# Slot records of 16 bytes and one index into destination and source rows for layer 1

## The chip, the cores and the metric

The kernel runs on one core of a Trainium2 chip. The metric is the device time of one execution in microseconds; the kernel before takes 3144.66 us, the median of three runs (3142.26 to 3145.16). A core has five engines with a queue each: TensorE (PE), VectorE (DVE), ScalarE (ACT), GpSimd (POOL) and SyncE (SP). SP and ACT issue plain DMAs; every gather or scatter by an index is issued by GpSimd. What follows counts the RGCN layers from 0, as the code does; the "layer 1" of the title is layer 0 here.

## The reference

There are 100,000 nodes with 64 features, 25,000 edges (`src`, `dst` sorted, a type out of 50). First a GIN-like layer runs over all nodes: neighbour sum, two 64x64 products with ReLU, batch norm over all nodes, ReLU and residual. Then comes a layer norm, then three relational layers, and a second layer norm:

```python
def _rgcn_layer(x, src, dst, etype, w_rel, w_root, bias):
    seg = dst * R + etype
    s = segment_sum(x[src], seg).reshape(n, R, d)
    cnt = segment_sum(ones, seg).reshape(n, R, 1)
    s = s / maximum(cnt, 1.0)                 # mean over the edges of one (dst, type)
    agg = einsum(s, w_rel)                    # each type's own weights, summed over types
    return agg + x @ w_root + bias
x = layernorm(x + gnn(x))
x = layernorm(x + rgcn3(relu(rgcn2(relu(rgcn1(x))))))
```

A node without an incoming edge gets no relational term: for it the three layers are a chain of products with `w_root` alone ("dense"). Only nodes that are the destination of some edge need more.

## The kernel before

Edges lie as 128 partitions x 200 columns (`TE`), in 25 groups (`GE`) of 8 columns; 128x8 rows of 64 features make one tile of 128x512. The relational product sorts the edges by type into 28,672 *slots* (`NS` = 128x224), in 28 groups (`GS`) of 128x8; 64 slots share one type's weights, and some slots stay empty. `addr_i` holds the slot of each edge.

1. *Sort and statistics* (`stat_step`). GpSimd gathers `x[dst]` and `x[src]` for all edges (L1383, 2 x 200 gathers of 128 rows). PE, ACT and DVE run the first layer's products over 148 tiles for the batch norm's mean and variance (L705 on DVE takes one statistic per tile). Meanwhile DVE builds a table, node to its position among the destinations (0: none). SP stores gathered rows and copies each slot tile's weights (`copy_weights`, L1160).
2. *Lookups* (`look_up`, L1391). For each edge GpSimd reads the table at the source node into the record `rec` = (edge number + 1, position of the source among the destinations or 0, key). The code issues all 200 before the first scatter (`LEAD = GE`).
3. *Early nodes, then the edge phase* (`edge`, L877). Per group g, DVE makes the layer-normed rows of the destinations (`vr`, stored by SP in `dst_rows0`) and of the sources. The source rows go to a tile `wide` of 8 x 68 floats, and L889 adds the record behind each row. GpSimd then scatters the 128x8 wide rows of 272 bytes to their slots (`to_slots`, L1399); the ring has four wide tiles. `slot_rows0` was zeroed at the start by 28 stores on SP (L1131), so that empty slots read as zeros.
4. *Rest of the nodes and run counts.* SP waits for all scatters and loads all of `slot_rows0` in four parts (L1221); DVE copies the records out (L925) and computes `lidx` and `row_i` (L932 to L935). PE turns the keys, they are shifted by one through DRAM (L1227, L1229), and scans give the number of edges of each (dst, type) run (`inv`). Then the tiles for layer 0's products are cleared (`slots_made`).
5. *Layers 0, 1, 2.* Slot part: for each of 28 groups GpSimd fetches the slot rows with 8 gathers, PE turns them (L1869), multiplies with the tile's weights (L1885), and DVE scales by `inv` (`mean`, L989). In layer 0, SP first loads the slot tile of source rows (L1237), and GpSimd overwrites, by `lidx` with a bounds check that skips the others, the rows whose source is itself a destination, since `dst_rows0` holds the corrected rows (L1440). In layers 1 and 2 all rows come by `row_i` from `rows1` and `rows2` (L1447), which hold destination rows first and slot rows behind them. Sum part: 25 chunks of 8 gathers from `msg_rows` (L1458), summed along runs on DVE. One dense tile is mixed into each step.
6. *End.* 25 groups are normed and scattered to the output (L1472).

The order on each engine is written out by hand; semaphores are waited for in queue order, so what stands behind a wait on an engine waits too. In the edge phase SP's order per group is the loads for group g+2, the store of the destination rows, and a few weight copies. GpSimd's order is gathers, lookups, scatters, layer 0's fetches.

Of the kernel before, what the change touches and what calls it, by code (L numbers as in the profile page):

```python
# [33 lines left out]
L = 3  # L34
P = 128
T = 8
# [16 lines left out]
WD = D + REC  # L53
# [37 lines left out]
LEAD = GE  # L91
QUART = TS // 4
# [60 lines left out]
def build(nc, x, src, dst, etype, W1, b1, W2, b2, gamma, beta, eps, w0_rel, w0_root, b0, w1_rel,  # L153
          w1_root, c1, w2_rel, w2_root, c2, out):
    ctx = ExitStack()
    with ctx:
# [12 lines left out]
        rows_of = [None] + [dram(f"rows{l}", (EP + NS, D)) for l in (1, 2)]  # L169
        dst_rows = [dram("dst_rows0", (EP, D))] + [rows_of[l][0:EP, :] for l in (1, 2)]  # L170
        node_hid = dram("node_hid", (GD * P, W))
        dst_hid = dram("dst_hid", (GE * P, W))
        padded_slots = dram("slot_rows0", (NS + PADS, WD))
        slot_rows = [padded_slots[0:NS, :]] + [rows_of[l][EP:EP + NS, :] for l in (1, 2)]
# [22 lines left out]
        zeros = sb("zeros", [P, T * WD])  # L197
# [83 lines left out]
        wide_flat = [sb(f"wide{h}", [P, T * WD]) for h in range(RING)]  # L281
        wide = [w[:, :].rearrange("p (t w) -> p t w", w=WD) for w in wide_flat]
# [7 lines left out]
        slot_rec = sb("slot_rec", [P, TS, 3])  # L290
        qidx = sb("qidx", [P, TS], I32)
        lidx = sb("lidx", [P, TS], I32)
        own_row = sb("own_row", [P, TS])
        row_i = sb("row_i", [P, TS], I32)
# [13 lines left out]
        rec_in = [agg[:, h * QUART * WD:(h + 1) * QUART * WD] for h in (0, 1, 2, 0)]  # L308
# [19 lines left out]
        def slot_view(l, g):  # L328
            return slot_rows[l].rearrange("(p t) w -> p t w", p=P)[:, g * T:(g + 1) * T, 0:D]

        def slot_tile(b):
            return wide_flat[b][:, 0:W].rearrange("p (t d) -> p t d", d=D)

        def record_view(g):
            return slot_rows[0].rearrange("(p t) w -> p (t w)", p=P)[:, bass.ds(g * T * WD, T * WD)]

# [32 lines left out]
        for u in range(U):  # L369
            plan[f"loaded{u}"] = [("early", 32 * uses("early", u)), ("edge", 16 * uses("edge", u) * (1 + is_dst(u))), ("dense", 32 * uses("dense", u)),  # L370
                                  ("mix", 32 * uses("mix", u))]
            plan[f"stored{u}"] = [("early", 16 * uses("early", u)), ("edge", 16 * uses("edge", u) * is_dst(u)), ("dense", 16 * uses("dense", u))]
# [42 lines left out]
        tab_out, looked = sem("table_stored"), sem("table_read")  # L415
        hid_out = [sem(f"hidden_stored{u}") for u in range(SU)]
        src_turned, src_copied, src_hid, src_relu = (sem("src_" + k) for k in ("turned", "copied", "hidden", "relu"))
        wide_ready = sem("wide_filled")
        scaled = sem("rows_scaled")
        scales = [0]  # L420
        wide_out = [sem(f"wide_scattered{h}") for h in range(RING)]
        s_rin = [sem(f"records_loaded{h}") for h in range(4)]
        s_key = sem("keys_moved")
        s_std = sem("y_std")
        slot_loaded = [sem(f"slot_loaded{h}") for h in range(RING)]
# [54 lines left out]
        def _(dve):  # L480
# [241 lines left out]
            def table():  # L722
                n = BLOCKS
                cums, marks = [wide_flat[h][0:n, 0:W] for h in range(2)], [wide_flat[2 + h][0:n, 0:W] for h in range(2)]
# [141 lines left out]
            def sum_x(stage, i, us):  # L866

                for u, p in us:
                    if stage in FIRST:
                        dve.wait_ge(S["v2_ready"], free("v2_ready", stage, i, u))  # L870
                    elif is_dst(u):
                        dve.wait_ge(S[f"stored{u}"], at(f"stored{u}", stage, 16 * (i + 1)))
# [4 lines left out]
            def edge(g):  # L877
                d, s, b = 2 * g, 2 * g + 1, g % RING
# [33 lines left out]
            dve.wait_ge(tab_out, 16 * 2)  # L912
            for g in range(GE):
                edge(g)
            for u in (0, 2):
                dve.wait_ge(S[f"stored{u}"], at(f"stored{u}", "edge", 16 + 16 * uses("edge", u)))
# [1063 lines left out]
```

## Time and profile before

| | |
|---|---|
| time, median of 3 | 3144.66 us |
| profiled execution: span from first to last instruction | 4131.7 us (no other time of that execution is listed) |
| busy: PE / DVE / ACT / POOL | 43% / 46% / 17% / 55% of the span |
| GpSimd's indirect DMAs | 2,272 of its 2,316 instructions, and 2 more for an open row |
| lookups | 746 to 1004 us |
| edge phase | 1199 to 1561 us |
| layer 0's slot part, from PE's first to GpSimd's last | 1643 to 1986 us |

One execution was profiled; times in its rows are microseconds from its first instruction. The trace is longer than a timed run, so durations in it are not durations of a timed run one to one. "Idle before it <- X" names what the engine's wait ended on; "remote" and "another core or an unknown queue" mean that the profile could not name it. "issue" is time in which the engine waited for nothing that the profile shows.

### The profile page before, as it was taken

How to read it: one execution, taken by the hardware profiler on the slowest of the kernel's cores; microseconds unless marked ns; L12 is line 12 of the kernel's file. 1: busy time of each engine (PE TensorE's matmuls, PEld its weight loads, DVE VectorE, ACT ScalarE, POOL GpSimd, SP SyncE). 2: the span in 40 equal slices, each digit the busy share in tenths (PEclk: the TensorE clock that was granted, in tenths of full speed). 3: DMA queues.
4: the chain of work that ended last, by engine and by line, in shares of the span. 5: the costliest groups of instructions: out<-in, count | busy, mean ns of one | idle time of the engine just before them, and what ended most of it. 6: DMA issues, size and time to landing. Idle time of an engine off the chain costs nothing.

```text
span 4131.7 us, 31938 instructions
## 1 busy us (share of the span) xinstructions
PE 1787.5 (43%) x7446; PEld 1192.1 (29%) x7551; DVE 1889.9 (46%) x6823; ACT 695.3 (17%) x1433; POOL 2262.4 (55%) x2316
## 2 busy tenths in 40 slices
PE   0156766322854441454434345543445667244000
PEld 0022323100433331343323234432334445133000
DVE  8433444110665553233445524444654667365532
ACT  0012222100411110122211112221112223011000
POOL 7755444775015554655556366655645553655576
PEclk9778887655976665777767767776766788577555
DMA  6355656211633335544422234542323444221110
GB/s 174 90 142 164 181 168 182 78 27 30 205 107 111 111 104 178 136 137 116 120 61 71 64 97 137 150 114 60 83 66 102 125 126 121 46 51 47 55 44 25
DMA packets 373593, 434.33 MB, mean 105 GB/s; under 512 B 114806, under 2 KB 215677, under 8 KB 372765
## 3 DMA queue, kind: packets, MB, share of 16 engines
q1 hardware_dynamic: 253792, 285.63, 23.6%
q0 software_dynamic: 72960, 61.83, 7.6%
q10 hardware_dynamic: 46652, 84.82, 6.5%
q8 instruction: 62, 1.02, 0.1%
q14 instruction: 127, 1.03, 0.1%
HBM read 284.70 MB, written 198.23 MB: 117 GB/s over the span
## 4 chain that ended last, share of the span: by engine, by line
another core or an unknown queue 31%; DVE 18%; PE 18%; issue 17%; ACT 7%; POOL 7%; DMA 1%; ACTq 1%; POOLq 0%; SPq 0%; DVEq 0%
POOL out_dram L1472 5%; DVE st L833 3%; PE bank L1736 3%; PE bank L1720 3%; PE bank L1885 3%; DVE vr L1005 3%; PE bank L1729 2%; ACT aT L1514 2%; PE bank L1798 2%; PE bank L1740 1%; DVE vr L858 1%; DVE vr L874 1%; PE bank L1712 1%; POOL gath L1458 1%
## 5 line engine op out<-in xcount | busy, mean ns | idle before, releaser
L1458 POOL DMA_INDIRECT gath<-msg_rows,addr_i x600 | 582.4, 971 | 445.5 <-issue 248.9
L1447 POOL DMA_INDIRECT wide<-rows,row_i x448 | 436.5, 974 | 280.4 <-issue 127.1
L1399 POOL DMA_INDIRECT slot_rows<-wide,addr_i x200 | 197.4, 987 | 369.0 <-DVE wide L889 312.5
L705 DVE BATCH_NORM_STATS2 ybn<-bank 128x6 f32<-128x512 f32 x148 | 103.2, 697 | 582.7 <-remote 296.8
L1440 POOL DMA_INDIRECT wide<-dst_rows,lidx x224 | 227.0, 1014 | 188.3 <-DMA wide<-slot_rows 93.3
L1736 PE MATMUL bank<-xT,w 128*128 128x512 f32 (+1 forms) x296 | 198.3, 758 | 286.0 <-issue 174.1
L1798 PE MATMUL bank<-aT,root 128*128 128x512 f32 x196 | 143.4, 823 | 405.8 <-ACT aT L1620 314.2
L1472 POOL DMA_INDIRECT out_dram<-vr,last_i x200 | 206.4, 1032 | 114.0 <-issue 60.7
L1712 PE MATMUL bank<-ident,vr 128*128 128x128 f32 (+1 forms) x392 | 84.5, 354 | 400.2 <-DVE vr L861 319.0
L1729 PE MATMUL bank<-aT,w 128*128 128x512 f32 (+1 forms) x296 | 182.7, 703 | 171.5 <-ACT aT L1514 95.7
L874 DVE SCALAR_TENSOR_TENSOR vr<-bank,xr 128x512 f32<-128x512 f32 x148 | 101.8, 688 | 285.7 <-remote 201.8
L1492 ACT ACTIVATE lns<-lns,const 128x8 f32<-128x8 f32 (+1 forms) x267 | 79.5, 298 | 898.7 <-DVE lns L844 704.7
L1391 POOL DMA_INDIRECT rec<-node_table,srci x200 | 193.2, 966 | 65.3 <-issue 65.3
L989 DVE TENSOR_TENSOR ring_d<-bank,inv 128x256 f32<-128x256 f32 x168 | 68.2, 421 | 342.5 <-remote 212.1
L1005 DVE SCALAR_TENSOR_TENSOR vr<-vr,keep,gath 128x64 f32<-128x64 f32 x597 | 169.9, 285 | 77.3 <-DVE vr L1005 31.6
L1885 PE MATMUL bank<-rel_w,aT 128*128 128x128 f32 (+1 forms) x672 | 170.6, 346 | 73.6 <-ACT xT L1586 63.4
L833 DVE BATCH_NORM_STATS2 st<-vr 128x6 f32<-128x64 f32 x1384 | 191.9, 213 | 5.2
L1712 PEld LDWEIGHTS bank<-ident,vr 128*128 128x128 f32 (+1 forms) x392 | 56.6, 178 | 421.8 <-DVE vr L861 336.9
L1620 ACT ACTIVATE aT<-bank,rootb 128x512 f32<-128x512 f32 x94 | 64.6, 687 | 653.5 <-remote 424.8
L1383 POOL DMA_INDIRECT gath<-in_x_dram,srci x104 | 101.0, 971 | 134.3 <-DVE agg L717 87.3
L1885 PEld LDWEIGHTS bank<-rel_w,aT 128*128 128x128 f32 x672 | 153.2, 260 | 65.5 <-ACT xT L1586 55.1
L1736 PEld LDWEIGHTS bank<-xT,w 128*128 128x128 f32 x296 | 57.3, 222 | 396.4 <-issue 231.9
(289 smaller groups left out, 4638.5 us busy)
## 6 DMA issues: line engine op xcount, KB each, us to landing
tile_w<-rel_all SPq DMA_DIRECT2D x448, 96.0 KB
rel_w<-tile_w SPq DMA_DIRECT2D x168, 256.0 KB
xr<-in_x_dram SPq DMA_DIRECT2D x101, 256.0 KB
node_hid<-aT ACTq DMA_DIRECT2D x97, 256.0 KB
xr<-node_hid SPq DMA_DIRECT2D x94, 256.0 KB
out_dram<-orow SPq DMA_DIRECT2D x94, 256.0 KB
msg_rows<-ring_d SPq DMA_DIRECT2D x84, 256.0 KB
rows<-ring_s ACTq DMA_DIRECT2D x56, 256.0 KB
```

Of the source, the lines that this page charges most:

```text
L833: ins = dve.bn_stats(stats_[0:p, u * T + j, :], buf[u][0:p, j * D:(j + 1) * D])
L1005: ins = stt(sums[:, row], prev, keep[:, g * T + t:g * T + t + 1], rows[:, row], ALU.mult, ALU.add)
L1391: pool.indirect_dma_start(out=rec[:, t, 1:2], out_offset=None, in_=node_table[:, :], in_offset=bass.IndirectOffsetOnAxis(ap=srci[:, t:t + ...
L1399: pool.indirect_dma_start(out=padded_slots[:, :], out_offset=bass.IndirectOffsetOnAxis(ap=addr_i[:, g * T + k:g * T + k + 1], axis=0), in_ ...
L1440: pool.indirect_dma_start(out=wide_flat[b][:, k * D:(k + 1) * D], out_offset=None, in_=dst_rows[0][:, :], in_offset=bass.IndirectOffsetOnA ...
L1447: pool.indirect_dma_start(out=wide_flat[b][:, k * D:(k + 1) * D], out_offset=None, in_=rows_of[l][:, :], in_offset=bass.IndirectOffsetOnAx ...
L1458: pool.indirect_dma_start(out=gath[b][:, k * D:(k + 1) * D], out_offset=None, in_=padded_msgs[:, :], in_offset=bass.IndirectOffsetOnAxis(a ...
L1472: pool.indirect_dma_start(out=out[:, :], out_offset=bass.IndirectOffsetOnAxis(ap=last_i[:, g * T + k:g * T + k + 1], axis=0), in_=vr[u][:, ...
L1729: mm(bank[2 * u][:, 0:w], w2[:, :], aT[u][:, 0:w], start=True, stop=True).then_inc(st_y, 1)
L1736: mm(bank[2 * u + 1][:, 0:w], w1[:, :], xT[u][:, 0:w], start=True, stop=True).then_inc(st_hid, 1)
L1798: mm(bank[2 * u + 1][:, 0:4 * p], root[1][:, :], aT[u][:, 0:4 * p], start=True, stop=True).then_inc(S["r1_ready"], 1)
L1885: ins = mm(bank[6 + h][:, (k % HT) * 2 * D:(k % HT) * 2 * D + wide_to], slots_t[n % 2][k % 2][:, (k // 2) * P:(k // 2 + 1) * P], w_ring[n ...
```

## The change

- The slot record gets a DRAM tensor of its own, `slot_records`, of 16 bytes a slot: (edge + 1, position, key, 0). It is zeroed by two stores. The source's row is no longer scattered.
- GpSimd looks up two groups ahead and scatters the records of a group as soon as its lookups have landed (`looked[g % 4]`), so lookups and scatters alternate by groups, without a wait for the edge phase. It then loads all records into `slot_rec` with one DMA on its own queue (`s_rin`).
- In the edge phase the source rows are normed in place in `vr`, and SP stores them, linearly, behind the destination rows in `rows0` (2 x 25,600 rows).
- Ahead of edge group 20 (`INDEX_STEP`), DVE waits for the records and computes `row_i` as before and `first_i`, the index into `rows0`: the destination row where the source is a destination, else the edge's own source row, else (empty slot) some valid row, another one for each slot.
- Layer 0 fetches by `first_i`, all 128 rows, without a bounds check and without slot tiles; its loop is now that of layers 1 and 2. PE's turning of the keys waits for `s_rin` and for the rest of the nodes.

```diff
+            for h in range(2):
+                sp.dma_start(record_view()[:, h * HALF * REC:(h + 1) * HALF * REC], zeros[:, :]).then_inc(s_zero, 16)
-            with sp.Fori(0, GS) as g:
-                sp.dma_start(record_view(g), zeros[:, 0:T * WD]).then_inc(s_zero, 16)
...
             def store_edge(g):
-                u = 2 * g % U
-                sp.wait_ge(S["x1_ready"], at("x1_ready", "edge", 2 * g + 1))
-                sp.dma_start(edge_rows(dst_rows[0], g), vr[u][:, :]).then_inc(S[f"stored{u}"], 16)
+                for n, rows in ((2 * g, dst_rows[0]), (2 * g + 1, src_rows)):
+                    u = n % U
+                    sp.wait_ge(S["x1_ready"], at("x1_ready", "edge", n + 1))
+                    sp.dma_start(edge_rows(rows, g), vr[u][:, :]).then_inc(S[f"stored{u}"], 16)
...
-                if g >= RING:
-                    dve.wait_ge(wide_out[b], 16 * T * nth_use(g - RING, RING))
-                norm_rows("edge", *at_s, vr, st, lns, lnb, LN1, wide[b][:, :, 0:D])
-                dve.wait_ge(looked, 16 * TE)
-                dve.tensor_copy(wide[b][:, :, D:WD], rec[:, g * T:(g + 1) * T, :]).then_inc(wide_ready, 1)
+                norm_rows("edge", *at_s, vr, st, lns, lnb, LN1)
+
+            def slot_indices():
+                dve.wait_ge(s_rin, 16)
+                e1, pos = slot_rec[:, :, 0], slot_rec[:, :, 1]
+                step(stt(inv[:, :], pos, 0.0, own_row[:, :], ALU.is_equal, ALU.mult))
+                step(stt(row_i[:, :], pos, -1.0, inv[:, :], ALU.add, ALU.add))
+                step(ts(inv[:, :], e1, 0.0, None, ALU.is_equal))
+                step(stt(tmps[:, :], own_row[:, :], -float(2 * EP), inv[:, :], ALU.add, ALU.mult))
+                step(stt(inv[:, :], e1, float(EP), tmps[:, :], ALU.add, ALU.add))
+                step(stt(inv[:, :], pos, 0.0, inv[:, :], ALU.is_equal, ALU.mult))
+                step(stt(first_i[:, :], pos, -1.0, inv[:, :], ALU.add, ALU.add), "indices_ready")
...
             for g in range(GE):
+                if g == INDEX_STEP:
+                    slot_indices()
                 edge(g)
...
-            for h in range(4):
-                dve.wait_ge(s_rin[h], 16)
-                ins = dve.tensor_copy(slot_rec[:, h * QUART:(h + 1) * QUART, :],
-                                      rec_in[h].rearrange("p (t w) -> p t w", w=WD)[:, :, D:D + 3])
...
             def to_slots(g):
-                b = g % RING
-                pool.wait_ge(wide_ready, g + 1)
-                for k in range(T):
+                for t in range(g * T, (g + 1) * T):
                     pool.indirect_dma_start(
-                        out=padded_slots[:, :],
...
-                        in_=wide[b][:, k, :], in_offset=None).then_inc(wide_out[b], 16)
+                        out=slot_records[:, :],
+                        out_offset=bass.IndirectOffsetOnAxis(ap=addr_i[:, t:t + 1], axis=0),
+                        in_=rec[:, t, :], in_offset=None).then_inc(rec_out, 16)
...
-            for g in range(LEAD):
+            for g in range(2):
                 look_up(g)
-            pool.wait_ge(s_zero, 16 * (2 + GS))
             for g in range(GE):
+                pool.wait_ge(looked[g % 4], 16 * T * nth_use(g, 4))
                 to_slots(g)
-                if g + LEAD < GE:
-                    look_up(g + LEAD)
...
+                if g + 2 < GE:
+                    look_up(g + 2)
+            pool.wait_ge(rec_out, 16 * TE)
+            pool.dma_start(slot_rec[:, :, :].rearrange("p t w -> p (t w)"), record_view()).then_inc(s_rin, 16)
             pool.wait_ge(s_dve, DV["indices_ready"])
...
-                    if l == 0:
-                        pool.wait_ge(slot_loaded[b], 16 * nth_use(n, RING))
...
+                    index = row_i if l else first_i
+                    if n >= RING:
                         pool.wait_ge(s_turned, n - RING + 1)
```

## Rows read from the trace of the kernel before

**Rows 1.** The page: the span, and busy time, share and instructions of each engine.
```profile
span 4131.7 us, 31938 instructions
PE 1787.5 (43%) x7446; PEld 1192.1 (29%) x7551; DVE 1889.9 (46%) x6823; ACT 695.3 (17%) x1433; POOL 2262.4 (55%) x2316
```

**Rows 2.** GpSimd's waits, whole span: line and releaser: us in total, times, longest.
```profile
POOL slot_rows L1399 <- DVE wide L889: 312.5, 15, 208.1
...
POOL wide L1440 <- DMA wide<-slot_rows: 93.3, 12, 25.1
```

**Rows 3.** GpSimd's operations by line: ns min/median/max, first and last start.
```profile
L1391 POOL DMA_INDIRECT rec<-node_table,srci x200: 940/944/1471, 746.3 to 1003.3; - x100
...
L1399 POOL DMA_INDIRECT slot_rows<-wide,addr_i x200: 954/958/1339, 1212.6 to 1569.9; - x100
...
L1440 POOL DMA_INDIRECT wide<-dst_rows,lidx x224: 991/997/1473, 1597.1 to 1985.2; - x112
...
L1447 POOL DMA_INDIRECT wide<-rows,row_i x448: 938/944/1482, 2368.6 to 3457.5; - x150
```

**Rows 4.** Timeline of GpSimd during the lookups: start, us, what, idle before it.
```profile
748.76 0.94 POOL L1391 DMA_INDIRECT rec<-node_table,srci  x1 [0.30 <-issue]
```

**Rows 5.** DVE's statistics (L705) in stretches 0:746, 746:1005, 1005:1035, 1035:1151, columns as rows 3.
```profile
L705 DVE BATCH_NORM_STATS2 ybn<-bank x94: 691/699/701, 178.1 to 741.4; 128x6 f32<-128x512 f32 x94
...
L705 DVE BATCH_NORM_STATS2 ybn<-bank x12: 515/699/700, 747.8 to 993.2; 128x6 f32<-128x512 f32 x11, 128x6 f32<-128x336 f32 x1
...
L705 DVE BATCH_NORM_STATS2 ybn<-bank x2: 698/699/700, 1015.7 to 1030.6; 128x6 f32<-128x512 f32 x2
...
L705 DVE BATCH_NORM_STATS2 ybn<-bank x40: 690/699/700, 1036.2 to 1150.2; 128x6 f32<-128x512 f32 x40
```

**Rows 6.** Stretches: length, PE, PEld, DVE, ACT, POOL busy, PEclk, DMA share, GB/s.
```profile
746.00:1004.00 258.00, 56.04 (x94) 21.29 (x92) 23.48 (x55) 15.60 (x23) 192.74 (x200) 0.52 0.13 33
1036.00:1150.00 114.00, 97.15 (x311) 45.94 (x309) 76.54 (x130) 47.53 (x78) 0.00 (x0) 0.98 0.67 201
...
1211.00:1562.00 351.00, 151.79 (x553) 110.25 (x561) 201.75 (x890) 44.19 (x95) 190.71 (x193) 0.61 0.34 107
```

**Rows 7.** Timeline of SP and GpSimd in the first 125 us, columns as rows 4.
```profile
43.69 22.20 SPq L1131 DMA_DIRECT2D slot_rows<-zeros  x28
...
120.47 1.82 SPq L1146 DMA_DIRECT2D dst_x<-gath  x4
...
106.26 1.91 POOL L1383 DMA_INDIRECT xT<-in_x_dram,dclamp  x1 [0.30 <-issue]
...
122.77 0.94 POOL L1383 DMA_INDIRECT gath<-in_x_dram,dclamp  x1 [5.61 <-DMA dst_x<-gath]
```

**Rows 8.** Timeline between the edge phase and layer 0, all engines.
```profile
1584.14 0.52 DVE L925 COPY slot_rec<-agg 128x168 f32<-128x168 f32 x2
...
1594.02 0.25 DVE L925 COPY slot_rec<-agg 128x168 f32<-128x168 f32 x1 [4.91 <-DMA agg<-slot_rows]
...
1596.47 0.45 DVE L935 SCALAR_TENSOR_TENSOR row_i<-slot_rec,inv 128x224 int32<-128x224 f32 x1
...
1597.10 1.04 POOL L1440 DMA_INDIRECT wide<-dst_rows,lidx  x1 [26.23 <-DVE row_i L935]
...
1642.94 1.08 PE L1869 MATMUL bank<-ident,wide 128*128 128x128 f32 x4 [4.92 <-DVE xT L977]
```

**Rows 9.** Edge phase on DVE: its first operation, the record copies by line, the second copy.
```profile
1198.58 0.68 DVE L874 SCALAR_TENSOR_TENSOR vr<-bank,xr 128x512 f32<-128x512 f32 x1
...
L889 DVE COPY wide<-rec x25: 172/174/176, 1211.5 to 1560.6; 128x32 f32<-128x32 f32 x25
...
1221.14 0.17 DVE L889 COPY wide<-rec 128x32 f32<-128x32 f32 x1
```

**Rows 10.** DVE's means (L989), two a slot group: layer 0; layer 1 without its first group.
```profile
L989 DVE TENSOR_TENSOR ring_d<-bank,inv x56: 414/424/426, 1648.1 to 2009.5; 128x256 f32<-128x256 f32 x56
...
L989 DVE TENSOR_TENSOR ring_d<-bank,inv x54: 411/424/426, 2434.3 to 2725.1; 128x256 f32<-128x256 f32 x54
```

More of the change, by code:

```diff
@@ L52 @@
 REC = 4
-WD = D + REC
 BIG = 1 << 23
@@ L90 @@
 EARLY_STEPS = 45
-LEAD = GE
-QUART = TS // 4
+INDEX_STEP = 20
 HOT_STEPS = 75
@@ L168, in build @@
         dst_x = dram("dst_x", (EP, D))
-        rows_of = [None] + [dram(f"rows{l}", (EP + NS, D)) for l in (1, 2)]
-        dst_rows = [dram("dst_rows0", (EP, D))] + [rows_of[l][0:EP, :] for l in (1, 2)]
+        rows_of = [dram("rows0", (2 * EP, D))] + [dram(f"rows{l}", (EP + NS, D)) for l in (1, 2)]
+        dst_rows = [rows_of[l][0:EP, :] for l in range(L)]
+        src_rows = rows_of[0][EP:2 * EP, :]
         node_hid = dram("node_hid", (GD * P, W))
         dst_hid = dram("dst_hid", (GE * P, W))
-        padded_slots = dram("slot_rows0", (NS + PADS, WD))
-        slot_rows = [padded_slots[0:NS, :]] + [rows_of[l][EP:EP + NS, :] for l in (1, 2)]
+        slot_records = dram("slot_records", (NS + PADS, REC))
         padded_msgs = dram("msg_rows", (NS + PADS, D))
@@ L280, in build @@
         ring_d = [sb(f"ring_d{h}", [P, W]) for h in range(2)]
-        wide_flat = [sb(f"wide{h}", [P, T * WD]) for h in range(RING)]
-        wide = [w[:, :].rearrange("p (t w) -> p t w", w=WD) for w in wide_flat]
+        wide = [sb(f"wide{h}", [P, W]) for h in range(RING)]
         gath = [sb(f"gath{h}", [P, W]) for h in range(RING)]
@@ L723, in table @@
                 n = BLOCKS
-                cums, marks = [wide_flat[h][0:n, 0:W] for h in range(2)], [wide_flat[2 + h][0:n, 0:W] for h in range(2)]
+                cums, marks = [wide[h][0:n, 0:W] for h in range(2)], [wide[2 + h][0:n, 0:W] for h in range(2)]
                 dve.wait_ge(hot_used, TE)
@@ L910, in _ @@
             rounds(dve, EARLY, U, lambda i, us: dense("early", i, us))
-            dve.wait_ge(tab_out, 16 * 2)
             for g in range(GE):
+                if g == INDEX_STEP:
+                    slot_indices()
                 edge(g)
-            for u in (0, 2):
+            for u in range(U):
                 dve.wait_ge(S[f"stored{u}"], at(f"stored{u}", "edge", 16 + 16 * uses("edge", u)))
@@ L1213, in _ @@
             load_nodes("dense", *dense_rounds[0])
-            for b in range(RING):
-                sp.wait_ge(wide_out[b], 16 * T * per_buffer(GE, RING, b))
-            sv = slot_rows[0].rearrange("(p t) w -> p (t w)", p=P)
-            for h in range(4):
-                if h == 3:
-                    sp.wait_ge(s_dve, DV["quarter_read"])
-                sp.dma_start(rec_in[h], sv[:, h * QUART * WD:(h + 1) * QUART * WD]).then_inc(s_rin[h], 16)
             def shift_keys():
@@ L1436, in _ @@
                     b = n % RING
[L1437 to L1444 removed]
+                    index = row_i if l else first_i
+                    if n >= RING:
                         pool.wait_ge(s_turned, n - RING + 1)
[L1446 to L1449 removed]
+                    for k in range(T):
+                        pool.indirect_dma_start(
+                            out=wide[b][:, k * D:(k + 1) * D], out_offset=None, in_=rows_of[l][:, :],
+                            in_offset=bass.IndirectOffsetOnAxis(ap=index[:, j * T + k:j * T + k + 1], axis=0)).then_inc(fetched[b], 16)
                 for h in range(2):
@@ L1533, in _ @@
                     for h in range(2):
-                        act.dma_start(tv[:, h * W:(h + 1) * W], wide_flat[h][0:BLOCKS, 0:W]).then_inc(tab_out, 16)
+                        act.dma_start(tv[:, h * W:(h + 1) * W], wide[h][0:BLOCKS, 0:W]).then_inc(tab_out, 16)
             act.wait_ge(s_dve, DV["y_var"])
@@ L1756, in _ @@
             pe.wait_ge(s_dve, DV["table_counted"])
-            done(mm(bank[6][0:BLOCKS, 0:1], before[0:BLOCKS, 0:BLOCKS], wide_flat[1][0:BLOCKS, W - 1:W], start=True, stop=True))
+            done(mm(bank[6][0:BLOCKS, 0:1], before[0:BLOCKS, 0:BLOCKS], wide[1][0:BLOCKS, W - 1:W], start=True, stop=True))
             for k in range(TABLE_STEP, FREE_STEPS):
```

69 lines of the change are left out of this document (20 added, 49 removed).

## Prediction

> **What bounds the kernel now.** I read the page's totals first [rows 1]: no engine is busy for more than 55% of the span and GpSimd leads, so the question is what GpSimd waits for. The list of GpSimd's waits [rows 2] names two long ones that this change touches: 312.5 us for the wide rows before the record scatters (208.1 in one piece) and 93.3 us for slot tiles in layer 0. Next the groups by line [rows 3]: a gather, lookup or scatter costs 0.94 to 1.00 us whatever it moves, and with the gap of 0.30 that the timeline shows between two [rows 4] one comes every 1.25 us (1.26 for the 272-byte scatter). There are 200+200 gathers, 200 lookups, 200 scatters, 672 slot gathers, 600 message gathers and 200 writes: 2,272, which at 1.249 make 2,838 us.
>
> The profiled execution is the slow one: its span is 4131.7 us (no time around it is listed) against a median of 3144.66, a ratio of 0.761. 2,838 fits into 3,144 with 306 left over for GpSimd's waits and its other work; in the trace 1,294 are left over. So much of the waiting seen here is probably shorter in a timed run, and which part decides this prediction. The main suspect shows in the statistics stage. While GpSimd runs the 200 lookups without a pause (746 to 1004), DVE gets one batch of statistics per 22.3 us (12 from 747.8 to 993.2); afterwards 40 follow at 2.92 us [rows 5]. In the same two stretches PE is busy 22% and 85%, at granted clocks of 0.52 (near the 1.2 GHz level) and 0.98 (near 2.4) [rows 6]. Other engines' signals seem held up while GpSimd issues without a break; I call that the hold-up.
>
> **The change, part by part.** All terms are in trace time first.
>
> Start. SP's 28 zero stores of 272 KB occupy 22.2 us of its queue; two smaller ones remain, so every later SP step comes up to 22.2 x 26/28 = 20.6 us earlier. The store that frees GpSimd's ring at 120.5 is one of them; GpSimd waited 5.6 us for it, until 122.8, and its gathers before that had been stretched to 1.9 us at worst by the traffic [rows 7]. Bounds 0 and -20.6; I take -12, as the gathers must first be done and later waits can eat a part.
>
> Lookups and scatters. The 200 scatters stay, lose nothing but the 14 ns between 0.958 and 0.944 at best (3 us in all), and now run between the lookups: one run of 400 x 1.25 = 500 us. It starts at 746 - 12 = 734 and ends at 1234. A group's lookup is 8 scatters (10 us) old when its scatter waits for it, so the added wait costs nothing unless landings exceed 10 us; behind it would stand the rest of the run. The record load, one 0.46 MB transfer now on GpSimd's own queue, replaces four on SP of 7.8 MB, which are the larger part of the 26.2 us for which GpSimd waited after its last scatter [rows 8]; with the last scatter's landing I take 9 us (bounds 3 and 26). Records are in at 1243.
>
> Edge phase. DVE loses its 0.17 us copy and its waits for the lookups and the ring. The first two groups came 9.6 us apart; over all 25 it was 349.1/24 = 14.5 [rows 9]. Freed I take 9.6. SP's queue gets 25 more 256 KB stores and a wait for the source rows, behind which stand the tile copies and the loads for group g+3; these are needed two groups (19 us) later, so the shift of about 4 us is covered; without that cover it would be up to 4 us x 25. New is a wait on DVE: ahead of edge group 20 it waits for the records. Behind it stand five edge groups, the rest of the nodes, the run counts and so everything in layer 0. Its seven operations on 128x224 cost up to 0.45 us each [rows 8], 3.2 in all, against the four copies and six operations that go.
>
> Edge end to layer 0. Before, the last edge rows were ready at 1560.6, GpSimd's first slot gather came at 1597.1 and PE's first slot transposes at 1642.9, 82 us after the edge end [rows 8, 9]. The remaining nodes now start at once and only the 10 us spent for the record loads (1584 to 1594) go: 72 us. GpSimd starts about 5 us after the edge end (its last stores) and is stopped by its ring of four after 32 gathers, 40 us, so PE is what layer 0 waits for.
>
> Layer 0's slots. SP's 28 tile loads and the wait for them go; every gather drops its bounds check (0.997 to 0.944, as in layers 1 and 2: 12 us over 224) but fetches all 128 rows instead of those with an entry. Layer 1 is exactly this form. From mean to mean layer 0 takes 361.4 us for 55 intervals, layer 1 290.8 for 53, which is 302 for 55 [rows 10]: -59. Bounds -12 (the bounds check alone, if the tile waits hid behind PE) and -93 (all of the waits in rows 2).
>
> **The sum, with the hold-up left out of both kernels.** By 746, 94 of 148 statistics are done [rows 5]; 54 at 2.92 end at 904, and the edge phase starts 48 us after them (1150.2 to 1198.6 in the trace [rows 5, 9]), at 952. Before: the lookups end at 1004, the first edge copy waits for them, and 25 groups of 8 x 1.263 = 10.1 us end at 1257; then 26.2 to the gathers and 45.8 to PE's first slots: 1329. After: group 20 is reached at 952 + 192 = 1144 and waits for the records until 1243, 3 us of indices, 5 x 9.6 = 48, then 72: 1366. So layer 0 starts 37 us later, with the 12 us from the start already in, and its slots give back 59: -22 us of trace. Whether that counts at 0.761 or in full gives -17 to -22; I take -20. Forecast 3144.66 - 20 = **3125 us**. Its own range: with layer 0 at -12 the sum is +25, at 0.761 3164; with -93 and the records 6 us earlier it is -62, in full 3083. A shorter distance between GpSimd's operations (1.10 us, say, which lies between the 0.94 of the operation alone and 1.249) ends 400 of them 60 us sooner, but before it ends the lookups 30 and the edge phase (then 9.6 a group) 13 sooner: -17 more, 3066.
>
> **Rivals.**
> 1. *The hold-up lengthens with the run: slower.* If timed runs have the hold-up too, 232 us more of GpSimd's run hold back the statistics. 94 + 12 are done by 993.2 and the next comes at 1015.7, the one after at 1030.6 [rows 5], so the hold-up outlasted the run's end (1004) by some 18 us. With the run ending at 1234, 10.6 more follow that next one until 1252 at 22.3 us, the other 30.4 at 2.92 end at 1341, and the edge phase starts at 1389 instead of 1199. It is then free of scatters: 240 + 3 + 72 puts PE's first slots at 1704, 61 later than 1643. For: rows 5 and 6, and that in the edge phase too groups alternate between quick and slow with the scatters. Against: the 987 us by which timed runs are shorter. It decides once layer 0 gives back less than 61; with half of its 59 (-30) it is +31 x 0.761 = +24: 3168. Chance 0.21.
> 2. *GpSimd's idle window is real and nothing is held up further: large gain.* The edge phase starts at 1199 as now, the records are in at 1243, before group 20, the edge ends at 1199 + 243 = 1442 and PE's first slots are at 1514, 129 earlier; with layer 0 -188, times 0.761 -143: 3002. For: the 208.1 us wait in rows 2. Against: rows 5, where the statistics' delay goes with that run. Chance 0.13.
> 3. *It shifts without effect.* Layer 0 waits for PE, not for tiles (its -12 bound), the start's 12 us vanish in later waits, and the later records cancel a shortened edge phase: 3144. Chance 0.13.
> 4. *Scatters slowed by a busy DVE: slower.* They move from beside a DVE that is busy 202 of 351 us to one that is busy 76.5 of 114 [rows 6]. Were GpSimd stopped for that share, they would grow by 251 x 0.67 = 168 us, all of it in front of group 20: 3125 + 168 = 3293. Against: 0.958 us per scatter beside that DVE, 0.944 per lookup beside one busy 23 of 258 us [rows 3, 6]. Chance 0.03. The Trainium skill (SBUF — State Buffer, "SBUF: two separate sides") has such a rule: VectorE in a two-port mode locks GpSimd out, so that it can't write the descriptors of its own DMAs; the trace has 14 ns to show for it.
>
> **How the numbers follow.** Forecast 0.50, rivals 0.21, 0.13, 0.13 and 0.03. About 0.2% (6 us) is what a measurement of this kernel tells from no change. Of the forecast's half, 0.43 is faster by more, 0.05 within, 0.02 slower; of rival 3, 0.02 and 0.10 and 0.01; rival 2 is faster, rivals 1 and 4 slower, but for 0.02 of rival 1 each that ends faster or within. Together 0.60, 0.17, 0.23. The range 3040 to 3170 leaves out most of rival 2 (0.10) and of the slower tail (0.10).
>
> **What would show it.** In the changed trace: lookups and scatters as one run from about 734 to 1234 or longer; statistics either paced at 22 us to its end (the hold-up lengthens) or not; a wait of DVE for the records ahead of the slot indices, zero in the trace if the hold-up is there; edge groups near 9.6 us; no GpSimd wait for slot tiles, and layer 0's means at layer 1's distance. An edge phase that starts where it did, with a quiet GpSimd beside it, would make the forecast too small a gain; a layer 0 no shorter than 350 us would make it too large.

## The result and the profile after

The changed kernel takes 3155.58 us (median of 5 runs, 3151.45 to 3157.97) against 3142.26 for the kernel before beside it: a ratio of 1.0041, 95% interval 1.0029 to 1.0054. It is 13 us slower, where 20 us faster was forecast. Run again with other kernels, on another occasion, it gave 1.0044 (1.0029 to 1.0058).

The trace behind rows 1 to 10 was of an execution that ran 31% longer than any timed one. The kernel before, profiled a second time, has a span of 3141.4 us, and all comparisons below are with that second trace. The page of it, span and busy time (columns as [rows 1]), and then the page of the changed kernel:

```profile
span 3141.4 us, 32043 instructions
PE 1607.3 (51%) x7551; PEld 1092.2 (35%) x7551; DVE 1890.4 (60%) x6823; ACT 694.4 (22%) x1433; POOL 2304.1 (73%) x2316
```
```profile
span 3154.3 us, 31538 instructions
PE 1582.4 (50%) x7446; PEld 1088.5 (35%) x7551; DVE 1886.4 (60%) x6795; ACT 694.1 (22%) x1433; POOL 2293.0 (73%) x2317
```

The same program takes 990 us less than in [rows 1]; GpSimd's share is 73% and not 55%. The page of the first trace had one more sign: it puts 31% of the chain that ended last down to "another core or an unknown queue", in a kernel on one core, and the page of the second names none. With the 0.30 between two operations it has hardly a pause. So the time is read as a ledger of GpSimd: its operations by line, and its waits. First the kernel before (second trace), operations by line (columns as [rows 3]; for L1440 and L1458 the view by groups: busy, mean ns, idle time before them and what ended it):

```profile
L1391 POOL DMA_INDIRECT rec<-node_table,srci x200: 938/944/1443, 548.3 to 810.2; - x100
...
L1399 POOL DMA_INDIRECT slot_rows<-wide,addr_i x200: 954/958/1435, 813.6 to 1078.3; - x100
...
L1440 POOL DMA_INDIRECT wide<-dst_rows,lidx x224 | 231.2, 1032 | 105.8 <-issue 67.6 <-DVE row_i L935 26.4 <-DMA wide<-slot_rows 11.7
...
L1458 POOL DMA_INDIRECT gath<-msg_rows,addr_i x600 | 594.3, 990 | 218.8 <-issue 208.4 <-DMA msg_rows<-ring_d 10.4
```

The same of the changed kernel (lookups L1368, scatters L1374, layer 0's gathers L1416, message gathers L1427):

```profile
L1368 POOL DMA_INDIRECT rec<-node_table,srci x200: 940/944/1397, 545.9 to 1045.7; - x100
...
L1374 POOL DMA_INDIRECT slot_records<-rec,addr_i x200: 954/959/1447, 567.3 to 1066.0; - x100
...
L1416 POOL DMA_INDIRECT wide<-rows,first_i x224 | 220.4, 984 | 136.0 <-issue 67.4 <-DMA rows<-vr 60.4 <-PE bank L1839 8.2
...
L1427 POOL DMA_INDIRECT gath<-msg_rows,addr_i x600 | 598.4, 997 | 220.9 <-issue 210.9 <-DMA msg_rows<-ring_d 10.0
```

The waits that were long in [rows 2] are gone from the kernel before: 312.5 us before the scatters is now 2.4, and 93.3 for slot tiles is 11.7. The ledger, in us from the first instruction ("index last" is the first experiment below):

| GpSimd | before | changed | difference | index last |
|---|---|---|---|---|
| first lookup | 548.3 | 545.9 | -2.4 | 546.1 |
| end of the last scatter | 1079.3 | 1067.0 | | 1070.0 |
| lookups and scatters take | 531.0 | 521.1 | -9.9 | 523.9 |
| layer 0's first gather | 1105.7 | 1129.4 | | 1078.8 |
| wait for it | 26.4 | 62.4 | +36.0 | 8.8 |
| first message gather | 1426.6 | 1435.4 | | 1377.8 |
| layer 0's slots take | 320.9 | 306.0 | -14.9 | 299.0 |
| from there to the last write | 1703.7 | 1707.8 | +4.1 | 1702.1 |

The differences add up to +12.9 us, which is what was measured. One entry is on the wrong side, the wait for layer 0's first gather. The changed kernel's timeline around it (start, us, idle time before it and what ended it):

```profile
1066.00 0.96 POOL L1374 DMA_INDIRECT slot_records<-rec,addr_i  x1 [0.30 <-issue]
1068.38 0.60 POOL L1390 DMA_DIRECT2D slot_rec<-slot_records  x1 [1.42 <-DMA slot_records<-rec,addr_i]
...
1072.18 0.55 DVE L881 SCALAR_TENSOR_TENSOR inv<-slot_rec,own_row 128x224 f32<-128x224 f32 x1 [140.37 <-DMA slot_rec<-slot_records]
...
1129.39 0.99 POOL L1416 DMA_INDIRECT wide<-rows,first_i  x1 [60.42 <-DMA rows<-vr]
...
1175.84 1.09 PE L1839 MATMUL bank<-ident,wide 128*128 128x128 f32 x4 [3.52 <-DVE xT L965]
```

DVE stands ahead of edge group 20 from 932 to 1072, as the records are not there. In that time the core is all but empty apart from GpSimd (stretches, columns as [rows 6]):

```profile
932.00:1072.00 140.00, 4.22 (x21) 3.93 (x22) 0.00 (x0) 0.40 (x1) 103.02 (x108) 0.51 0.05 8
```

Once the records are in, it is the other way round: five edge groups that could have been done in those 140 us are done now, and GpSimd waits for the last one's source rows to be stored. The records would have been enough for the indices at 1076. The kernel before had its 26.4 us at this place (second trace, timeline): its four record copies waited 4.2 to 5.5 us each for a part of the 7.8 MB, then the indices followed.

```profile
1097.97 0.25 DVE L925 COPY slot_rec<-agg 128x168 f32<-128x168 f32 x1 [4.21 <-DMA agg<-slot_rows]
...
1102.62 0.25 DVE L925 COPY slot_rec<-agg 128x168 f32<-128x168 f32 x1 [4.40 <-DMA agg<-slot_rows]
...
1105.07 0.45 DVE L935 SCALAR_TENSOR_TENSOR row_i<-slot_rec,inv 128x224 int32<-128x224 f32 x1
...
1105.70 1.04 POOL L1440 DMA_INDIRECT wide<-dst_rows,lidx  x1 [26.44 <-DVE row_i L935]
```

### The profile page after: what moved, and what is told of

Read it like the earlier page. It is cut to its first block and busy times, and to the rows that moved or that the text cites. A ratio compares the mean times of both kernels' runs of the same rounds, so it can differ in the third digit from the quotient of the medians.

```text
span 3154.3 us, 31538 instructions
## 1 busy us (share of the span) xinstructions
PE 1582.4 (50%) x7446; PEld 1088.5 (35%) x7551; DVE 1886.4 (60%) x6795; ACT 694.1 (22%) x1433; POOL 2293.0 (73%) x2317
## 3 DMA queue, kind: packets, MB, share of 16 engines
q8 instruction: 62, 1.02, 0.1%
q14 instruction: 124, 1.02, 0.1%
## 5 line engine op out<-in xcount | busy, mean ns | idle before, releaser
L1427 POOL DMA_INDIRECT gath<-msg_rows,addr_i x600 | 598.4, 997 | 220.9 <-issue 210.9
L1416 POOL DMA_INDIRECT wide<-rows,row_i x448 | 446.8, 997 | 138.7 <-issue 135.9
L1416 POOL DMA_INDIRECT wide<-rows,first_i x224 | 220.4, 984 | 136.0 <-issue 67.4
L1374 POOL DMA_INDIRECT slot_records<-rec,addr_i x200 | 200.6, 1003 | 61.0 <-issue 61.0
L1368 POOL DMA_INDIRECT rec<-node_table,srci x200 | 198.8, 994 | 60.9 <-issue 60.9
L1698 PE MATMUL bank<-aT,w 128*128 128x512 f32 (+1 forms) x296 | 160.5, 624 | 24.8 <-ACT aT L1483 24.5
L1855 PE MATMUL bank<-rel_w,aT 128*128 128x128 f32 (+1 forms) x672 | 151.6, 313 | 31.2 <-ACT xT L1555 29.7
L1705 PE MATMUL bank<-xT,w 128*128 128x512 f32 (+1 forms) x296 | 161.1, 626 | 2.1 <-ACT xT L1489 2.1
L1792 PE MATMUL bank<-xT,w 128*128 128x512 f32 x50 | 42.4, 942 | 219.5 <-ACT xT L1536 219.5
L1855 PE MATMUL bank<-rel_w,xT 128*128 128x128 f32 (+1 forms) x672 | 149.3, 309 | 0.0
L1839 PE MATMUL bank<-ident,wide 128*128 128x128 f32 x336 | 60.3, 308 | 170.5 <-DMA wide<-rows,row_i 106.8
L1687 PE MATMUL bank<-bias,pick 128*128 128x512 bf16 (+1 forms) x236 | 116.3, 493 | 56.4 <-DMA xr<-in_x_dram 20.7
L1855 PEld LDWEIGHTS bank<-rel_w,aT 128*128 128x128 f32 x672 | 133.3, 228 | 21.2 <-ACT xT L1555 13.4
```

The source lines that it names most:

```text
L1368: pool.indirect_dma_start(out=rec[:, t, 1:2], out_offset=None, in_=node_table[:, :], in_offset=bass.IndirectOffsetOnAxis(ap=srci[:, t:t + ...
L1374: pool.indirect_dma_start(out=slot_records[:, :], out_offset=bass.IndirectOffsetOnAxis(ap=addr_i[:, t:t + 1], axis=0), in_=rec[:, t, :], i ...
L1416: pool.indirect_dma_start(out=wide[b][:, k * D:(k + 1) * D], out_offset=None, in_=rows_of[l][:, :], in_offset=bass.IndirectOffsetOnAxis(ap ...
L1427: pool.indirect_dma_start(out=gath[b][:, k * D:(k + 1) * D], out_offset=None, in_=padded_msgs[:, :], in_offset=bass.IndirectOffsetOnAxis(a ...
L1687: mm(dest[0:p, :], pick3[:, 0:p], bias[:, :], start=True, stop=False, skip_group_check=True)
L1698: mm(bank[2 * u][:, 0:w], w2[:, :], aT[u][:, 0:w], start=True, stop=True).then_inc(st_y, 1)
```

## The experiments

Medians taken on different occasions are compared by their ratio to the kernel before, run beside them each time.

**The kernel before, profiled once more.** No edit.

> The kernel before, unchanged, profiled once more. The trace on which the forecast rests has a span of 4131.7 us against 3143 in timed runs; the changed kernel's has 3154.3. Theory A (that trace was of a disturbed execution): the span is near 3141, GpSimd's operations follow each other at 1.25 us with no pause between its last gather and its last record scatter, the statistics are not held up beside the lookups (more than 50 of them done in that time, not 12), and layer 0's first gather comes about 40 us earlier than in the changed kernel (1129.4), near 1090, with a slot part some 25 us longer. Rival B (the hold-up belongs to the kernel before): the span is again over 4000 or the statistics again come at 22 us.

Measured: span 3141.4, one time of 3143.13. Layer 0's first gather is at 1105.7, not 1090, so 23.7 us ahead of the changed kernel's. The statistics beside the lookups (L705 in the stretch 548 to 812; columns as [rows 5]):

```profile
L705 DVE BATCH_NORM_STATS2 ybn<-bank x34: 690/699/700, 549.1 to 643.7; 128x6 f32<-128x512 f32 x34
```

34 came in 95 us, one per 2.87 us, beside a GpSimd that issued lookups without a pause; that was all that was left of the 148, fewer than the 50 expected. In [rows 5] it was one per 22.3 us. The hold-up belongs to the execution that was profiled first, not to the kernel. What held that one up stays open: no second trace shows it.

**The index operations last.** On DVE alone:

```diff
             for g in range(GE):
-                if g == INDEX_STEP:
-                    slot_indices()
                 edge(g)
...
             dense("dense", *dense_rounds[0])
+            slot_indices()
```

> The changed kernel with DVE's wait for the records and the seven index operations moved from ahead of edge group 20 to behind the edge phase and the first round of the remaining nodes. Theory A (five edge groups stand behind the wait, while the records come at 1072 whatever DVE does): GpSimd starts layer 0 at about 1077 instead of 1129.4, the time falls by 45 to 53 us to 3102 to 3110, under the kernel before. Rival B (layer 0 is set by the run counts and PE, the wait is harmless): the same within 6 us, 3150 to 3160. Rival C (the 46 us from GpSimd's first gather to PE's first slots stay, and the ring of four stops GpSimd): about half, 3125 to 3135.

Measured: 3091.34, ratio 0.9849 (0.9835 to 0.9863): 47 us faster than the kernel before and 60 faster than the changed one, some 10 more than expected. GpSimd and PE at the place (timeline):

```profile
1069.06 0.96 POOL L1373 DMA_INDIRECT slot_records<-rec,addr_i  x1 [0.30 <-issue]
1071.46 0.60 POOL L1389 DMA_DIRECT2D slot_rec<-slot_records  x1 [1.44 <-DMA slot_records<-rec,addr_i]
1078.82 0.99 POOL L1415 DMA_INDIRECT wide<-rows,first_i  x1 [6.77 <-DVE first_i L888]
...
1099.68 1.09 PE L1838 MATMUL bank<-ident,wide 128*128 128x128 f32 x4 [3.52 <-DVE xT L964]
```

The first gather comes 50.6 us sooner. PE follows it after 21 us instead of 46, as the first round of the remaining nodes is done too, so GpSimd's ring of four no longer stops it: layer 0 takes 7 us less (the 8.2 us on PE in the changed kernel's L1416 row). That was not expected, and neither was that the rest takes 5.7 us less (1702.1 against 1707.8), but in the traces of all these runs that part lies anywhere between 1702 and 1712. With the wait out of the way, all that the change meant to save is there: 50.4 us by the ledger (-2.2 at the start, -7.1 in lookups and scatters, -17.6 in the wait, -21.9 in layer 0, -1.6 in the rest).

**The index operations earlier.** `INDEX_STEP = 10` instead of 20.

> The changed kernel with DVE's wait for the records ahead of edge group 10 instead of 20. Theory A: ten more edge groups at 10.4 us stand behind the wait, layer 0 starts at about 1233, the time is 3155 + 104 = 3260 (3245 to 3270). Rival B (the wait is harmless, the records come early enough): 3150 to 3160.

Measured: 3248.58, ratio 1.0351 (1.0336 to 1.0366), 97 us over the changed kernel or 9.7 for each group moved behind the wait. The two waits (line and releaser: us in total, times, longest) are 100 us longer than in the changed kernel, where they are 140.4 and 60.4:

```profile
DVE inv L881 <- DMA slot_rec<-slot_records: 240.2, 1, 240.2
...
POOL wide L1416 <- DMA rows<-vr: 161.8, 1, 161.8
```

So the price of the wait is the number of edge groups behind it times 10 us, and at 20 it still costs 50.

**The 28 zero stores put back.**

```diff
+            with sp.Fori(0, GS) as g:
+                sp.dma_start(unused_flat[:, bass.ds(g * T * 68, T * 68)], zeros[:, :]).then_inc(s_zero, 16)
...
-            pool.wait_ge(s_zero, 16 * 4)
+            pool.wait_ge(s_zero, 16 * (4 + GS))
```

> The changed kernel with the 28 zero stores of 272 KB at the start put back, to a tensor that nothing reads, GpSimd's lookups waiting for them as its scatters did before. The forecast had 12 us for them (bounds 0 and 20.6). If the start counts in full on a GpSimd that never pauses: 3155 + 12 = 3168 (up to 3176). Rival: the gathers' own rate sets the start and the stores lie beside it: 3150 to 3160.

Measured: 3157.12, ratio 1.0059 (1.0047 to 1.0071): 0.0018 over the changed kernel, some 6 us, with intervals that overlap. The trace shows what there is: one wait of 4.9 us for the store of gathered rows, and a first lookup at 550.5 instead of 545.9.

```profile
POOL gath L1364 <- DMA dst_x<-gath: 4.9, 1, 4.9
```

That is the rival's 3150 to 3160: about 5 us, not 12.

**All lookups first**, on top of index last:

```diff
-            for g in range(2):
+            for g in range(GE):
                 look_up(g)
             for g in range(GE):
                 pool.wait_ge(looked[g % 4], 16 * T * nth_use(g, 4))
                 to_slots(g)
-                if g + 2 < GE:
-                    look_up(g + 2)
```

> On top of the changed kernel with the index operations last (3091): GpSimd issues all 200 lookups and then the 200 record scatters, as the kernel before did, instead of weaving them by groups. Theory A (GpSimd has no pause between its first lookup and its last scatter in either order): same, 3085 to 3097. Rival B (weaving pays, since scatters and lookups side by side keep more transfers in flight): over 6 us slower, 3097 to 3110.

Measured: 3096.58, ratio 0.9853 (0.9835 to 0.9871) against 0.9849: the same. GpSimd's idle time before the scatters is the plain gap, but for one piece of 3.2 us. By itself weaving is worth nothing that these times tell.

**Scatters that wait for the edge phase**, on top of index last, with the lookups woven:

```diff
                 pool.wait_ge(looked[g % 4], 16 * T * nth_use(g, 4))
+                pool.wait_ge(S["x1_ready"], at("x1_ready", "edge", 2 * g + 2))
                 to_slots(g)
```

> On top of the changed kernel with the index operations last (3091): each group's record scatters wait again for that group's edge rows, as they did before the change. In the kernel before the edge phase was started at 698 and its first copy waited 67 us for the lookups, so the edge phase is the earlier of the two. Theory A (that wait was no cost in a timed run, so taking it away gained nothing): same, 3085 to 3097, GpSimd idle for under 5 us between 546 and its last scatter. Rival B (the edge phase does hold the scatters back, the first groups above all): 3100 to 3140.

Measured: 3258.5, ratio 1.0369 (1.0352 to 1.0386), 163 us slower. The expectation overlooked that weaving brings the first scatter forward from 811 to 567, where no edge row exists yet:

```profile
737.77 1.00 POOL L1373 DMA_INDIRECT slot_records<-rec,addr_i  x1 [170.47 <-DVE vr L852]
```

So this run could not tell what the wait costs in the old order; the next one does.

**Both halves of the old order**, on top of index last: all lookups first, and the wait above.

> On top of the changed kernel with the index operations last (3091 to 3096): both halves of the old order at once, all 200 lookups first and each group's scatters waiting for that group's edge rows. The run with the wait alone took 163 us more, as its first scatter was due at 567 and waited 170.5 us for an edge phase that begins at 690. With the lookups in front the first scatter is due at about 811, when the edge phase is already done with a dozen groups. Theory A (only weaving makes the wait cost anything, so in the old order the decoupling was worth nothing): same as the kernel without either, 3088 to 3100, no idle time of GpSimd over 5 us before the first scatter. Rival B (the wait costs by itself): over 3110.

Measured: 3100.8, ratio 0.9863 (0.9844 to 0.9881), which overlaps index last (0.9835 to 0.9863) and all lookups first (0.9835 to 0.9871). GpSimd's waits before its scatters:

```profile
POOL slot_records L1373 <- issue: 63.6, 200, 3.0
```

So with the lookups in front the edge phase is ahead of the scatters anyhow. From the first lookup to the last scatter the traces have 526.3 us here, 525.0 with all lookups first and 523.9 in index last. Weaving and decoupling together gain 2.4 us by the traces and nothing that the times tell, and weaving needs the decoupling.

**A bounds check in layer 0**, on top of index last (all indices lie inside it):

```diff
-                            in_offset=bass.IndirectOffsetOnAxis(ap=index[:, j * T + k:j * T + k + 1], axis=0)).then_inc(fetched[b], 16)
+                            in_offset=bass.IndirectOffsetOnAxis(ap=index[:, j * T + k:j * T + k + 1], axis=0),
+                            **({} if l else dict(bounds_check=2 * EP - 1, oob_is_err=False))).then_inc(fetched[b], 16)
```

> On top of the changed kernel with the index operations last (3091): layer 0's 224 gathers get a bounds check back (all their indices are inside it, so the same rows are fetched). Theory A (GpSimd sets the pace in layer 0, each gather costs 0.997 instead of 0.944): 224 x 0.053 = 12 us slower, 3099 to 3107. Rival B (PE or the landings pace layer 0): under 4 us slower, 3088 to 3095.

Measured: 3107.28, ratio 0.9883 (0.9866 to 0.9899): 0.0034 or 11 us over index last, as 224 x 0.05 says; the traces have 306.5 against 299.0 us from layer 0's first gather to the first message gather, 7.5 of it. Layer 0's gathers have a median of 1.000 instead of 0.944:

```profile
L1415 POOL DMA_INDIRECT wide<-rows,first_i x224: 992/1000/1393, 1079.3 to 1373.6; - x112
```

**100 more lookups**, on top of index last, into a tile that nothing reads:

```diff
+                    if k % 2:
+                        pool.indirect_dma_start(
+                            out=again[:, t:t + 1], out_offset=None, in_=node_table[:, :],
+                            in_offset=bass.IndirectOffsetOnAxis(ap=srci[:, t:t + 1], axis=0)).then_inc(again_in, 16)
...
+            pool.wait_ge(again_in, 8 * TE)
```

> On top of the changed kernel with the index operations last (3091): 100 more lookups into a tile that nothing reads, woven among the others. Theory A (one operation of GpSimd is 1.249 us of the time, and a timed run has the distance that the trace has): 125 us slower, 3210 to 3222. Rival B (a timed run has a shorter distance, 1.10 as the forecast allowed): 110 or less, under 3203. Rival C (GpSimd has slack there): under 60, 3091 to 3150.

Measured: 3225.22, ratio 1.0262 (1.0245 to 1.0279): 0.0413 or 130 us over index last, 1.30 for each and not 1.25. The trace has 98.4 us busy and 30.5 idle for the hundred, so a timed run has the trace's distance and GpSimd has no slack there:

```profile
L1373 POOL DMA_INDIRECT again<-node_table,srci x100 | 98.4, 984 | 30.5 <-issue 30.5
```

**The index operations right behind the edge groups**, ahead of the first round of the remaining nodes, and **the changed kernel once more** beside it:

```diff
             for g in range(GE):
-                if g == INDEX_STEP:
-                    slot_indices()
                 edge(g)
+            slot_indices()
```

> The changed kernel with the wait and the index operations behind the 25 edge groups but ahead of the first round of the remaining nodes. Theory A: GpSimd starts layer 0 at about 1079 all the same, but PE's first slots come some 46 us after that, as in the changed kernel (1129.4 to 1175.8), so GpSimd's ring of four (40 us) stops it for about 8 us: 8 to 12 us slower than with the index operations behind that round, 3099 to 3108. Rival B (GpSimd's start is all that counts): 3088 to 3096. Rival C (PE's start is all that counts): 3113 to 3120.

> The changed kernel itself, beside the other two on the same chip, as their base: 1.0041 times the kernel before, 3150 to 3160. From its trace: a wait of about 62 us between GpSimd's last scatter and layer 0's first gather.

Measured: 3101.18, ratio 0.9869 (0.9844 to 0.9893), not told apart from index last; the changed kernel 3158.28, ratio 1.0044 (1.0029 to 1.0058), with its wait of 60.3 us for the source rows. The time lies in theory A's range, but that is no support for it, as the stall that it expected is not there: PE's first slots come at 1118.45, 39 us behind GpSimd's first gather at 1079.40 and not 46, since PE had done its first products of that round during the wait. A ring of four just covers 39. (The four times are 3093.95, 3096.05, 3106.32 and 3107.07, and the trace is of the first; what the two longer ones did is not shown.)

```profile
POOL wide L1415 <- DVE first_i L888: 7.2, 1, 7.2
...
POOL wide L1415 <- PE bank L1838: 0.3, 1, 0.3
```

**A busy DVE beside lookups and scatters**, on top of index last, to price the fourth rival by itself:

```diff
+        busy_a, busy_b = sb("busy_a", [P, W]), sb("busy_b", [P, W])
...
             dense("dense", *dense_rounds[0])
+            step(dve.memset(busy_a[:, :], 1.0))
+            for _ in range(80):
+                step(tt(busy_b[:, :], busy_a[:, :], busy_a[:, :], ALU.mult))
             slot_indices()
```

> On top of the changed kernel with the index operations last (3091 to 3096): while DVE waits for the records it multiplies a 128x512 tile by itself 80 times (some 58 us of 0.7 us each, from about 1009 on, into a tile that nothing reads). In the changed kernel's trace, of 292 lookups and scatters beside a DVE that works 68% of the time 71 took over 1 us (mean 1.014), of 107 beside an idle DVE none (mean 0.957). Theory A (DVE's operations on two wide tiles delay a part of GpSimd's): the 50 or so operations in that stretch go from a mean of 0.964 to 1.02 to 1.12, the time grows by 3 to 8 us. Rival B (the fourth rival of the forecast: GpSimd stands still for the whole of DVE's busy share): some 1.6 us each and over 40 us. Rival C (the long ones came from the DMA traffic beside the edge phase, not from DVE): mean 0.96 to 0.97, under 2 us.

Measured: 3105.17, ratio 0.9874 (0.9858 to 0.9891), 0.0025 or 8 us over index last, whose interval (0.9835 to 0.9863) it just overlaps. GpSimd's operations between 1009 and 1067, first of index last, then with the busy DVE (busy, mean ns | idle):

```profile
L1373 POOL DMA_INDIRECT slot_records<-rec,addr_i x30 | 28.9, 964 | 9.1 <-issue 9.1
L1367 POOL DMA_INDIRECT rec<-node_table,srci x17 | 16.5, 971 | 5.2 <-issue 5.2
```
```profile
L1377 POOL DMA_INDIRECT slot_records<-rec,addr_i x25 | 28.6, 1145 | 7.6 <-issue 7.6
L1371 POOL DMA_INDIRECT rec<-node_table,srci x16 | 18.3, 1147 | 4.9 <-issue 4.9
```

Nearly every one takes 0.18 us longer beside DVE operations of 0.693 us. 41 of them make 7.4 us; from the first lookup to the last scatter the traces differ by 6.1 us (530.0 against 523.9). So there is such an effect, somewhat over the 1.02 to 1.12 of theory A and far from rival B.

## Why the prediction was wrong

**What bounds the kernel.** That GpSimd's operations set the time, at 1.25 us each, was read rightly from [rows 3, 4] and the time of the runs; 100 more of them cost 1.30 each. So was the choice to leave the hold-up out of the sum.

**Start, -12.** Measured -2.4; putting the stores back delayed the first lookup by 4.6. Mis-sized: most of the 20.6 us on SP lay beside gathers that GpSimd had to do anyway.

**Lookups, scatters, records.** It reckoned 500 us from the first lookup and 9 more to the records, 509 in all; measured 521.1 and 5.2, 526.3. For the kernel before it reckoned 511 (746 to 1257), and the second trace has 531.0. Both run some 20 us over, mainly since the mean of an operation lies above the median that was multiplied: 994 and 1003 ns for the changed kernel's lookups and scatters, 992 and 1025 for those of the kernel before, which also idles 4.3 and 2.4 us at their start.

**Edge phase and the wait at group 20.** The step has the right shape: DVE arrives, waits for the records, and five groups stand behind. It said a wait of 99 us; it was 140.4, because the statistics were over at 641.5 and DVE arrived at 932, only 386 us behind the first lookup. Behind the wait it reckoned 9.6 us a group; about 10 were measured.

**Layer 0's start, +37.** By PE's first slots it is +38.0 (1137.8 to 1175.8), which is in part luck. The start gave 9.6 us less than forecast and the records came 17.3 later behind the first lookup (526.3 for 509), but from the records to PE's first slots it took 103.6 us and not 3 + 48 + 72 = 123, and the kernel before needed 589.5 from its first lookup to PE's first slots where the sum had 583. The sum followed PE alone, too. GpSimd's first gather moved by 23.7, and GpSimd is what layer 0 is paced by; its ring then stood for 8.2 us.

**Layer 0's slots, -59: the step that failed.** The term was the difference between 361.4 us for layer 0 and 302 for layer 1's form in [rows 10]. In the second trace layer 0 of the kernel before goes as fast as its layer 1, 55 intervals in 280.5 us against 280.2, and in the changed kernel layer 0's 55 take 251.2: -29.3, half of the term (means of DVE, columns as [rows 10]; first the kernel before, layers 0 and 1, then the changed kernel's layer 0):

```profile
L989 DVE TENSOR_TENSOR ring_d<-bank,inv x56: 416/425/426, 1142.9 to 1423.4; 128x256 f32<-128x256 f32 x56
...
L989 DVE TENSOR_TENSOR ring_d<-bank,inv x56: 411/424/426, 1715.7 to 1995.9; 128x256 f32<-128x256 f32 x56
```
```profile
L977 DVE TENSOR_TENSOR ring_d<-bank,inv x56: 411/424/426, 1181.0 to 1432.2; 128x256 f32<-128x256 f32 x56
```

Counted from GpSimd's first gather, which moved by 23.7 us where PE's first slots moved by 38.0, the same stage gives -14.9; the other 14.4 are GpSimd's lead over PE at the start, 46.5 us against 32.1. Either way layer 0 ends 8.8 us later.

The 93.3 us of waits for slot tiles were a trait of that execution. What is left to save on GpSimd is the bounds check (224 gathers, 231.2 us busy against 220.4, so 10.8) and one tile wait of 11.7 us, less the 8.2 that GpSimd now waits for PE. The measured -29.3 lies within the bounds that the prediction gave, -12 and -93, and with it in place of -59 the same sum is +8 and not -22: one term, taken at twice its size, turned the sign.

The prediction had the means to see it. It had counted that 2,272 operations at 1.249 us leave 306 us of a timed run for all waits and all other work of GpSimd, where the trace had 1,294. Of the waits in [rows 2], 312.5 and 93.3 us, both can't fit into 306 beside the others. It took [rows 10] at full length all the same, from that same trace.

**The rivals.** The first, a hold-up that lengthens, had the sign and nothing else: beside the run of 400 operations the changed kernel's last 33 statistics came at their usual pace and were done at 641.5. The second is out, since GpSimd's pause before the scatters is 2.4 us, not 208.1. The third was the nearest in size, but the parts do have effects; they nearly cancel.

The fourth is a real effect at a small price. In the changed kernel, of 293 lookups and scatters up to 932, beside a DVE that works 262 of 386 us, 71 take over 1 us, each of them overlapping an elementwise operation of DVE on two tensors (as do 162 of the other 222, so the overlap alone shows little); of the 107 afterwards, beside an idle DVE, none does. The mean is 1.014 against 0.957. The kernel before pays for it too: 85 of its 400 take over 1 us in the second trace. The 14 ns that the prediction set against this rival are no effect of DVE: beside the idle DVE too the medians are 0.944 for a lookup and 0.958 for a scatter. The rule that the prediction put beside this rival is that of the Trainium skill (SBUF — State Buffer, "SBUF: two separate sides"): a DVE operation in a two-port mode locks GpSimd out, so that it can't write its descriptors, and one with two inputs from SBUF does so only against a GpSimd operation that reads SBUF. The multiplications of the run with a busy DVE are of the second kind, and the lookups and scatters beside them take their indices from SBUF tiles (`srci`, `addr_i`). The runs agree that there is such a stop, though not that it lasts for a whole instruction of DVE: they show a mean of 0.18 us of each operation beside a DVE that is busy 92% (56.9 of 62 us), where the forecast's fourth rival had taken DVE's whole busy share. Which access is held up is not shown.

## What to carry to other kernels

Compare the span of the profiled execution with the timed runs before reading any wait from it. Where they differ by 31%, only what can't stretch (counts of operations and the duration of one) may carry a term; the waits and the distances between stages may not, and counts times durations bound how much waiting can be left at all. For a queue that never rests, write its ledger: work that is taken from its neighbours counts only if it shortens one of its few waits. And a wait put ahead of work that doesn't need it can cost all of that work: here five groups of 10 us, gone by moving seven operations, which with 10 us more behind them made a loss of 13 us a gain of 47.

## What the runs showed of the hardware

In the run with the busy DVE, a chain of multiplications of a 128x512 tile in SBUF by itself lengthened nearly every indirect DMA that GpSimd issued beside it from 0.96 to 1.15 us. And one execution of this kernel on one core took 31% longer than its timed ones, with GpSimd at its usual median of 0.94 us per lookup and the waits between stretched (312.5 and 93.3 us, against 2.4 and 11.7 in the second trace); the cause was not found.
